# Two of the eight matmul steps of a LoRA sum moved ahead of a transposed tile

## The diff under test

The first two steps of effective A (`a_effective(0)` and `a_effective(1)`) run right behind the first column sum, in banks 4 and 5, which tiles 4 and 5 have not used yet; the other six stay where they were, in banks 2 to 7. ScalarE copies both out (`first_a_out`), into the front half of slot 0, from which the steps have been computed, and tiles 4 and 5 wait for these copies. Part 0's store waits for them alone. The first lora_b load, which fills slot 0, now also waits for the largest value of part 0 and for its store. Part 0's maximum is taken on VectorE ahead of the rounding of tile 7, and steps 0 and 1 of effective B use banks 0 and 1 as soon as these are evicted.

```diff
--- before.py
+++ after.py
@@ -114,8 +114,8 @@
         def head_buf(g):
             return ring32[:, 2 * (g - 2):2 * (g - 1), 1, :, :].rearrange("p g u n -> p g (u n)")
 
-        a_part = halves[4:6] + halves[0:2]
-        b_part = a_part
+        b_part = halves[4:6] + halves[0:2]
+        a_part = [slot(0)[:, 0:D // 2]] + b_part[1:]
         a_rows = slot(2)
         a_f16 = slot(3).bitcast(F16).rearrange("p (h i) -> p h i", h=2)
         bst32 = b_st[:, :, :].rearrange("p g n -> p (g n)").bitcast(F32)
@@ -227,6 +227,7 @@
         pa_full = sem("pa_full")
         pa_act = sem("pa_act")
         pa_dve = sem("pa_dve")
+        first_a = sem("first_a")
         a_peaks = sem("a_peaks")
         ag_dram = [sem(f"ag_dram{n}") for n in range(NBLK)]
         ag_in = sem("ag_in")
@@ -396,6 +397,9 @@
 
             def load_lora_b(c):
                 sp.wait_ge(pa_full, 2 * c + 2)
+                if c == 0:
+                    sp.wait_ge(a_peaks, 1)
+                    sp.wait_ge(ag_dram[0], 16)
                 sp.dma_start(lb_slot(c), lora_b[c]).then_inc(lb_in[c], 16)
 
             def load_gates(b):
@@ -629,8 +633,11 @@
                 load_lora_a(c)
 
             def store_a_part(c):
-                pool.wait_ge(pa_act, c + 1)
-                pool.wait_ge(pa_dve, c + 1)
+                if c == 0:
+                    pool.wait_ge(first_a, 2)
+                else:
+                    pool.wait_ge(pa_act, c)
+                    pool.wait_ge(pa_dve, c)
                 pool.dma_start(ag_rows[:, :, c * NW:(c + 1) * NW],
                                a_part[c].rearrange("p (q i) -> p q i", q=NQ // 2)).then_inc(ag_dram[c], 16)
 
@@ -896,11 +903,15 @@
             def a_eff_out(c):
 
                 act.wait_ge(pa_full, 2 * c + 1)
-                if c < 2:
-                    act.wait_ge(q_rows, SUMS)
+                if c == 1:
                     act.wait_ge(dve_rows, 1)
-                    act.wait_ge(q_turned[4 + c], 16)
+                    act.wait_ge(q_turned[5], 16)
                 act.activation(a_part[c][:, 0:NW], psum[:, 2 * c, :], ACT.Copy).then_inc(pa_act, 1)
+
+            def first_a_out(h):
+
+                act.wait_ge(pa_full, h + 1)
+                act.activation(a_part[0][:, h * NW:(h + 1) * NW], psum[:, PT + h, :], ACT.Copy).then_inc(first_a, 1)
 
             def shared_hi():
 
@@ -918,8 +929,12 @@
             def b_eff_out(c):
 
                 act.wait_ge(be_full, 2 * c + 1)
-                act.wait_ge(ag_dram[c], 16)
-                act.wait_ge(a_peaks, c + 1)
+                if c == 0:
+                    act.wait_ge(q_rows, SUMS)
+                    act.wait_ge(q_turned[4], 16)
+                else:
+                    act.wait_ge(ag_dram[c], 16)
+                    act.wait_ge(a_peaks, c + 1)
                 act.activation(b_part[c][:, 0:NW], psum[:, 2 * c, :], ACT.Copy).then_inc(be_act, 1)
 
 
@@ -940,6 +955,8 @@
             turn_out(3, [0])
             for t in range(PT, TILES):
                 relu_rows(t)
+                if t > PT and t < TILES - 1:
+                    first_a_out(t - PT - 1)
             for b in range(NBATCH):
                 def column(j):
 
@@ -964,7 +981,8 @@
                     for t in range(SUMS):
                         sum_rows(t)
                     for c in range(NBLK):
-                        a_eff_out(c)
+                        if c:
+                            a_eff_out(c)
                         if c < 2:
                             ctx_block(b, 1, [c])
                     ctx_block(b, 1, [2])
@@ -1098,6 +1116,8 @@
                 bank_free(blk(b, 0, j), t)
                 if t == CB and b:
                     pe.wait_ge(col_row, j + 1)
+                if b == 0 and j == 0 and (t == PT or t == PT + 1):
+                    pe.wait_ge(first_a, t - PT + 1)
                 if b == 0 and j == 1:
                     pe.wait_ge(be_dve if t % 2 else be_act, t // 2 + 1)
 
@@ -1107,9 +1127,11 @@
                 pe.wait_ge(gmat_in, 1)
                 if n % 2 == 0:
                     pe.wait_ge(la_in[c], 16)
-                pe.wait_ge(evicted, n + 1)
+                if n >= 2:
+                    pe.wait_ge(evicted, n + 1)
+                bank = n if n >= 2 else PT + n
                 for h in range(2):
-                    last = pe.matmul(psum[:, n, :], g_pad[:, (1 - h) * GQ:(3 - h) * GQ], la_slot(c)[:, 2 * (n % 2) + h, :],
+                    last = pe.matmul(psum[:, bank, :], g_pad[:, (1 - h) * GQ:(3 - h) * GQ], la_slot(c)[:, 2 * (n % 2) + h, :],
                                      start=(h == 0), stop=(h == 1))
                 last.then_inc(pa_full, 1)
 
@@ -1118,7 +1140,10 @@
                 c = n // 2
                 if n % 2 == 0:
                     pe.wait_ge(lb_in[c], 16)
-                pe.wait_ge(pa_dve if n % 2 else pa_act, c + 1)
+                if n >= 2:
+                    pe.wait_ge(pa_dve if n % 2 else pa_act, c)
+                else:
+                    pe.wait_ge(evicted, n + 1)
                 for h in range(2):
                     last = pe.matmul(psum[:, n, :], g_pad[:, (1 - h) * GQ:(3 - h) * GQ], lb_slot(c)[:, 2 * (n % 2) + h, :],
                                      start=(h == 0), stop=(h == 1))
@@ -1168,6 +1193,8 @@
                 for t in range(PT):
                     group1(0, t, 3, True)
                 column_sum(0, 0)
+                for n in range(2):
+                    a_effective(n)
                 pe.wait_ge(pats, 6)
                 for t in range(PT, TILES):
                     tile_start(0, 0, t)
@@ -1175,7 +1202,7 @@
                         group1(0, t, g, True)
                     if t > PT + 1:
                         column_term(0, range(t + 1) if t == PT + 2 else [t])
-                for n in range(8):
+                for n in range(2, 8):
                     a_effective(n)
                 for n in range(8):
                     b_effective(n)
@@ -1612,14 +1639,12 @@
                 if b == 0 and j == 0:
                     for t in range(TILES):
                         evict1(b, j, t)
-                    copy_a(0)
                     ctx_group(b, j + 1, 0)
                     copy_a(1)
                     ctx_group(b, j + 1, 1)
                     copy_a(2)
                     copy_a(3)
                     row_terms(b)
-                    peak_a(0)
                     peak_a(1)
                     peak_a(2)
                     ctx_group(b, j + 1, 2)
@@ -1654,8 +1679,11 @@
 
             def peak_a(c):
 
-                dve.wait_ge(pa_act, c + 1)
-                dve.wait_ge(pa_dve, c + 1)
+                if c == 0:
+                    dve.wait_ge(first_a, 2)
+                else:
+                    dve.wait_ge(pa_act, c)
+                    dve.wait_ge(pa_dve, c)
                 dve.tensor_reduce(AMX[:, c:c + 1], a_part[c], AX.X, ALU.max, apply_absolute_value=True).then_inc(a_peaks, 1)
 
             def peaks_a():
@@ -1669,15 +1697,18 @@
             def copy_a(c):
 
                 dve.wait_ge(pa_full, 2 * c + 2)
-                if c < 2:
+                if c == 1:
+                    dve.wait_ge(q_turned[5], 16)
+                dve.tensor_copy(a_part[c][:, NW:2 * NW], psum[:, 2 * c + 1, :]).then_inc(pa_dve, 1)
+
+            def copy_b(c):
+
+                dve.wait_ge(be_full, 2 * c + 2)
+                if c == 0:
                     dve.wait_ge(q_rows, SUMS)
-                    dve.wait_ge(q_turned[4 + c], 16)
-                dve.tensor_copy(a_part[c][:, NW:2 * NW], psum[:, 2 * c + 1, :]).then_inc(pa_dve, 1)
-
-            def copy_b(c):
-
-                dve.wait_ge(be_full, 2 * c + 2)
-                dve.wait_ge(ag_dram[c], 16)
+                    dve.wait_ge(q_turned[4], 16)
+                else:
+                    dve.wait_ge(ag_dram[c], 16)
                 dve.tensor_copy(b_part[c][:, NW:2 * NW], psum[:, 2 * c + 1, :]).then_inc(be_dve, 1)
 
             def peak_b(c):
@@ -1822,6 +1853,7 @@
             variance([7])
             round1(6)
             scale_row(7)
+            peak_a(0)
             round1(7)
             column_low(0)
             for t in range(SUMS, TILES):
```

More of the change, by code:

```diff
@@ L1671, in copy_a @@
                 dve.wait_ge(pa_full, 2 * c + 2)
-                if c < 2:
-                    dve.wait_ge(q_rows, SUMS)
-                    dve.wait_ge(q_turned[4 + c], 16)
+                if c == 1:
+                    dve.wait_ge(q_turned[5], 16)
                 dve.tensor_copy(a_part[c][:, NW:2 * NW], psum[:, 2 * c + 1, :]).then_inc(pa_dve, 1)
@@ L1679, in copy_b @@
                 dve.wait_ge(be_full, 2 * c + 2)
-                dve.wait_ge(ag_dram[c], 16)
+                if c == 0:
+                    dve.wait_ge(q_rows, SUMS)
+                    dve.wait_ge(q_turned[4], 16)
+                else:
+                    dve.wait_ge(ag_dram[c], 16)
                 dve.tensor_copy(b_part[c][:, NW:2 * NW], psum[:, 2 * c + 1, :]).then_inc(be_dve, 1)
```

## The program it belongs to

```python
def fake_quant(x, scale, zp):
    q = jnp.clip(jnp.round(x / s + z), 0, 255)
    return (q - z) * s

x = x + matmul(fake_quant(layernorm(x)), fake_quant(ctx))     # (2,1024,2048) x (2,2048,2048)
y = layernorm(x)
A_eff = jnp.einsum('bn,nri->bri', gate, lora_A)               # gate (8,16), lora_A (16,32,2048)
B_eff = jnp.einsum('bn,nor->bor', gate, lora_B)               # lora_B (16,2048,32)
Ax = jnp.einsum('bri,bti->btr', A_eff, y_flat)                # y as 8 groups of 256 tokens
delta = jnp.einsum('bor,btr->bto', B_eff, Ax)
Ax_s = jnp.einsum('ri,bti->btr', lora_A_shared, y_flat)
out = x + y @ kernel + bias + delta + jnp.einsum('or,btr->bto', lora_B_shared, Ax_s)
```

## Baseline

| | before |
|---|---|
| median of 3 executions | 1031.1 us (1030.22 to 1031.44) |
| profiled execution, its own time | 1030.27 us |
| span of the profile | 1028.7 us |
| TensorE busy | 991.2 us (96% of the span) |
| VectorE busy | 541.4 us (53%) |
| ScalarE busy | 297.5 us (29%) |
| GpSimd busy | 216.0 us (21%) |
| mean DMA rate | 176 GB/s |

### One profiled run, no edit

How to read it: one execution, slowest core, us unless ns; L and a number is a source line. 1 busy time by engine, 2 the same in 40 slices (tenths; PEclk the granted TensorE clock), 3 DMA queues, 4 the chain that set the end, 5 groups by cost and what they waited for, 6 DMA issues and landing times.

```text
span 1028.7 us, 12034 instructions
## 1 busy us (share of the span) xinstructions
PE 991.2 (96%) x4663; PEld 460.6 (45%) x4663; DVE 541.4 (53%) x771; ACT 297.5 (29%) x214; POOL 216.0 (21%) x228
## 2 busy tenths in 40 slices
PE   3799999899999999999999999999999999999997
PEld 1343444455544444444444444455554444444443
DVE  7866867899554665465313765998251032014001
ACT  5572522363131242142214531364130021012000
POOL 3201100020104015015101643321105005005000
PEclk9999999999999999999999999999999999999999
DMA  8889981689756155446969852778734024014001
GB/s 357 297 246 388 390 296 44 159 166 202 195 198 242 62 194 193 176 151 196 337 171 280 320 203 99 174 126 162 184 125 149 24 106 160 20 41 143 11 32 41
DMA packets 140283, 181.48 MB, mean 176 GB/s; under 512 B 112720, under 2 KB 112976, under 8 KB 127824
## 3 DMA queue, kind: packets, MB, share of 16 engines
q1 hardware_dynamic: 126480, 125.85, 42.0%
q0 software_dynamic: 12608, 50.86, 13.5%
q10 hardware_dynamic: 1152, 4.19, 1.0%
HBM read 124.26 MB, written 29.36 MB: 149 GB/s over the span
## 4 chain that ended last, share of the span: by engine, by line
PE 82%; DVE 10%; DMA 4%; ACT 2%; issue 1%; POOL 0%; DVEq 0%; SPq 0%; ACTq 0%; POOLq 0%
PE psum L1255 19%; PE psum L1257 19%; PE psum L1256 19%; PE psum L1050 18%; PE psum L1278 2%; DMA stage<-in_w 2%; DVE hl L1579 1%; PE psum L1112 1%; DVE ring L1533 1%; DMA stage<-in_ctx_in 1%; DVE stats L1559 1%; PE psum L1267 1%; PE psum L1266 1%; DVE xn L1569 1%; DVE stats L1440 1%
## 5 line engine op out<-in xcount | busy, mean ns | idle before, releaser
L1255 PE MATMUL psum<-ring,lhs 128*128 128x512 f16 x1000 | 379.0, 379 | 0.4 <-DVE ring L1533 0.4
L1256 PE MATMUL psum<-ring,lhs 128*128 128x512 f16 x1000 | 379.0, 379 | 0.0
L1257 PE MATMUL psum<-ring,lhs 128*128 128x512 f16 x1000 | 379.0, 379 | 0.0
L1050 PE MATMUL psum<-ring,lhs 128*128 128x512 bf16 x1024 | 229.8, 384 | 9.6 <-DVE ring L1499 4.0
L1050 PEld LDWEIGHTS psum<-ring,lhs 128*128 128x128 bf16 x1024 | 100.5, 99 | 133.6 <-issue 11.0
L1255 PEld LDWEIGHTS psum<-ring,lhs 128*128 128x128 f16 x1000 | 97.8, 98 | 118.1 <-DVE ring L1533 0.9
L1257 PEld LDWEIGHTS psum<-ring,lhs 128*128 128x128 f16 x1000 | 97.8, 98 | 118.0
L1256 PEld LDWEIGHTS psum<-ring,lhs 128*128 128x128 f16 x1000 | 97.8, 98 | 117.3
L1586 DVE SCALAR_TENSOR_TENSOR x<-psum,sc,x 128x512 f32 (+1 forms) x63 | 44.6, 746 | 200.7 <-PE psum L1267 199.9
L679 POOL TENSOR_TENSOR x<-x,bias_sb 128x512 f32<-128x512 f32 (+1 forms) x64 | 94.1, 1495 | 140.4 <-ACT x L959 113.0
L827 ACT ACTIVATE ring<-stage,sc 128x2048 f16<-128x2048 f32 x32 | 63.7, 2000 | 194.8 <-PE psum L1257 139.8
(11 more groups left out here) (176 smaller groups left out, 686.8 us busy)
## 6 DMA issues: line engine op xcount, KB each, us to landing
stage<-in_w SPq DMA_DIRECT2D x38, 1024.0 KB, 6.3
stage<-in_ctx_in SPq DMA_DIRECT2D x29, 1024.0 KB, 7.8
out<-x POOLq DMA_DIRECT2D x62, 256.0 KB, 3.4
xn<-in_x SPq DMA_DIRECT2D x8, 1024.0 KB, 8.2
x<-in_x POOLq DMA_DIRECT2D x4, 2048.0 KB, 15.1
x<-in_x POOLq DMA_DIRECT2D x7, 1024.0 KB, 13.1
lhs<-in_lora_a POOLq DMA_DIRECT2D x4, 1024.0 KB, 9.4
lhs<-in_lora_b SPq DMA_DIRECT2D x4, 1024.0 KB, 8.9
```

The source lines that it names most:

```text
L1050: last = pe.matmul(psum[:, t, :], lhs_q[:, k, t * P:(t + 1) * P], ring_q[:, g, j % 2, u, :], start=(k == 0), stop=(k == KT - 1 and not by_pe))
L1255: pe.matmul(psum[:, t, :], hi, ring[:, g, 0, u, :], start=(kk == 0), stop=False)
L1256: pe.matmul(psum[:, t, :], hi, ring[:, g, 1, u, :], start=False, stop=False)
L1257: last = pe.matmul(psum[:, t, :], lo, ring[:, g, 0, u, :], start=False, stop=False)
```

## Measured

Change in run time: -0.19%.

| | before | after |
|---|---|---|
| median of 12 executions | 1030.23 us (1028.27 to 1031.44) | 1028.07 us (1025.89 to 1030.52) |
| ratio, 95% interval | | 0.9981 (0.9973 to 0.999) |
| profiled execution, its own time | 1030.27 us | 1030.52 us |
| span of the profile | 1028.7 us | 1028.9 us |

The medians are 2.16 us apart, and the ratio stands for 2.0 us, 1.0 to 2.8 us. The prediction of 1028.8 us started from a median of three, 1031.1 us, which twelve executions put at 1030.2 us; what it says of the change is the 2.3 us. Executions of one kernel spread over 3 to 5 us here, and the one profiled after the change is the slowest of its twelve. Its trace shows what the change moved, and also one way in which the gain gets lost again.

The account below looks back on a forecast made before the run. It took TensorE's idle, half-speed stretch and then the wait for the last context load, with DMA engines full, as the bounds. 1.2 us for the store and about 1.1 us for starved stretches made 2.3 us less: 1028.8 us, range 1027.0 to 1030.9.

Parts of the forecast that it names:

- The sum: At the last context load before the second column sum: 2.3 us sooner, everything behind it shifting by as much.
- 1.2 us for the store: In the load queue: part 0's 0.52 MB store falls into the slack of 67 to 72 us, 1.2 us less.
- the second term: From 76 to 82 us, at 339 GB/s: about 1.1 us less of stretches now starved of requests.
- The starts that it rested on: Ahead of the load queue: part 0's store lands at an estimated 71.5 us, the first lora_b load leaves at 71.4 us.
- The rival in which a late store holds all loads up: Behind the first lora_b load: store lands some 3 us late, end 1032.0 us; no own chance, slower overall 0.09.
- TensorE's lead: At the end of the parts of A: TensorE could be 4.6 us early, but the chain doesn't get that much.
- The step that was missing: In the half-speed stretch, 49.5 to 54.0 us: a busy TensorE should keep the clock high, up to 2.2 us back.
- Everything behind shifts by as much: Behind the last context load: all that follows comes sooner by the same 2.3 us.

## Looking back

### Why the prediction was right

**The main cause.** The start of the second block's column sum waits for the last context load, which stands at the end of a queue of 1 MB loads, and from about 73 us the DMA engines are the limit. Before the change they had moved 61 GB/s from 69 to 70 us and nothing from 70 to 72 us. Part 0's 0.52 MB store (the first two steps of effective A) now goes out at 63.2 us and lands at 71.2 us, so its bytes fill that slack and leave the crowded stretch. With this store moved alone (it carried raw rows of lora_a of the same size), and all of TensorE's work left where it was, the kernel took 1028.39 us against 1030.04 us, 1.65 us less (1.0 to 3.4 us by the ratio's interval), where the whole change gives 2.16 us less (1.0 to 2.8 us). With the whole change and 3.6 us of useless matmuls put back on TensorE the kernel took 1027.23 us, no more than without them. With 1.05 MB of useless stores added it took 1029.36 us, against 1028.12 us for the change alone beside it. Bytes in that stretch count. TensorE's work there doesn't by itself; it counts only by when it lets loads and stores go out. The slack, in windows of the kernel before (the DMA share and the GB/s stand last):

```profile
69.00:70.00 1.00, 1.00 (x4) 0.45 (x3) 0.00 (x0) 0.30 (x1) 0.00 (x0) 1.00 0.18 61
70.00:72.00 2.00, 2.00 (x6) 0.88 (x5) 0.59 (x1) 2.00 (x2) 0.00 (x0) 1.00 0.00 0
```

**The sum.** The prediction was 2.3 us less, by two terms. The first was 1.2 us for the store, from its size at 427 GB/s. With the store moved alone the last context load was converted 1.14 us sooner (94.22 instead of 95.36 us): right. The second was 1.1 us for requests that stand earlier, since 339 GB/s from 76 to 82 us left room (88 GB/s below 427 for 6 us is 1.2 us). After the change this stretch moved 424 GB/s, and with the later lora_b loads held back to about their old times the conversion came 0.9 to 1.45 us later: the size is right in the traces. The reason given, engines starved of requests, is not shown. The DMA share was 1.03 at those 339 GB/s, so the engines counted as busy, and with the loads held back the stretch still moved 403 GB/s; there the stores of the other parts of A went out some 5 us sooner all the same. In the times the second term doesn't show; with the requests held back the kernel took 1028.33 us, 0.2 us from the changed one. In the traces the two terms and the rest make 2.54 to 3.1 us, and the median moved by 2.16 us, as some of it gets lost again (below). That the sum of 2.3 us came so near is in part luck. The prediction gave a chance of 0.57 to a gain of more than 0.2%; the gain is 0.19% by the ratio and 0.21% by the medians, too near that border to say on which side it lies.

**The starts that it rested on.** The store was estimated to land at 71.5 us, with an allowance of 1.4 us for landing that no row gave, and landed at 71.2 us; the first lora_b load was to leave about when it did, at 71.4 us, and left at 71.29 us. The rival in which a late store holds all loads up didn't come about. The Trainium skill, "DMA: Bandwidth & Descriptors", section "Rules for kernel authors", says that spreading DMAs over issuing engines doesn't help bandwidth, because they run on the same 16 DMA engines and interleave. The trace agrees: moving a store of GpSimd's queue made the last load of SyncE's queue land 1.14 us sooner.

**TensorE's lead.** It was to be up to 4.6 us at the end of A: 3.44 us moved and 1.2 us from the clock, capped by tile 7's transpose. It was 5.1 us (76.6 instead of 81.7 us), as A started 1.6 us sooner instead of 1.2: tile 7 was to wait until about 63.09 us, when a lora_a load behind its transpose had gone out, but that load now went out at 62.71 us and tile 7 had started at 62.48 us, ahead of it. That the chain wouldn't get this lead was right: the last context load went out 5.06 us sooner and its conversion began 2.54 us sooner.

**The step that was missing.** The prediction took it that the clock stays high once the idle stretch is filled. There it does: the granted clock is 1.00 from 46 to 58 us, where it was 0.50 from 49.5 to 54 us. But what was taken out of TensorE's way came back as a new wait: with loads as the limit, effective B stops for 3.3 to 3.7 us for its third load. In one profile of the changed kernel the granted clock fell to 0.50 from 86.8 us on, during this wait, and the next four steps took 9.95 us; in the other the wait was as long, the clock stayed at 1.00, and they took 7.13 us. A third profile, of the changed kernel with useless stores added, had a wait of 3.70 us, the clock at 0.50 from 86.2 us on, and 9.75 us. The first has the column sum at 101.13 us and took 1030.52 us, the second has it at 98.27 us and took 1028.14 us. The lower clock had moved to a place where it makes TensorE the chain, the sequence of work that ends last. The steps took 2.8 us longer, and of the column sum's start that cost about 2.3 us, by this estimate: the sum starts 6.0 us behind the start of the last conversion where that is the chain (92.25 and 98.27 us), which from 92.82 us would have been 98.8 us, and it started at 101.13 us. The clock in the slow profile:

```profile
85.00:86.80 1.80, 0.00 (x0) 0.00 (x0) 0.15 (x1) 1.80 (x2) 0.00 (x0) 0.99 1.06 444
86.80:88.00 1.20, 0.12 (x1) 0.12 (x1) 1.17 (x2) 0.78 (x2) 0.00 (x0) 0.50 1.01 423
88.00:91.00 3.00, 3.00 (x4) 1.40 (x5) 2.93 (x4) 0.00 (x0) 0.10 (x1) 0.50 0.99 418
91.00:93.60 2.60, 2.60 (x4) 1.01 (x3) 0.00 (x0) 1.38 (x2) 1.35 (x2) 0.50 0.94 359
93.60:95.40 1.80, 1.80 (x5) 0.76 (x4) 0.96 (x2) 1.31 (x1) 0.00 (x0) 1.00 0.79 303
```

These are windows of the first profile after the change; columns as above, the granted clock is the third number from the end. At its old place it cost little: with useless matmuls in the idle stretch of the kernel before the clock stayed at 1.00, A started 1.0 us and the column sum 0.88 us sooner, and the kernel took 1030.29 us against 1030.05 us, within the spread. The Trainium skill, "TensorE: Matmul & The Clock Gate", section "HAM oscillation — how this bites in real kernels", describes a wait for DMA after which TensorE goes on at the lower clock. Two of the three traces agree (the four steps took 9.95 and 9.75 us instead of 7.13 us), the other doesn't have it at as long a wait.

**Everything behind shifts by as much.** From the column sum's start to the end of the span eight profiles of this study have 926.7 to 928.3 us, whatever lies ahead of it. So the shift is handed on, but with a spread of 1.6 us that is near the gain itself: one profile can't show a gain of this size, and the first one after the change doesn't.

**What stays open.** How the rest of about 0.5 us divides. Earlier requests are worth 0.9 us or more in the traces, and the wait with its lower clock takes back about 2.3 us in an execution that has it; that the second hides the first fits the run with useless matmuls, in which the wait was 0.5 us and the time the lowest (1027.23 us), but in how many executions the clock falls there wasn't measured. The mean clock of a whole execution is known, not its place: of the changed kernel's 24 executions the 8 with a mean of 0.996 or less have a median of 1029.0 us, the 16 above it 1027.7 us. The lower clock would also explain why 1.05 MB more delayed the last conversion by 2.1 to 2.7 us and the kernel by 1.24 us only: with the loads that late the column sum waited for them, lower clock or not (it started at 100.94 us, against 101.13 us in the slow profile without those bytes), so executions that had it lost nothing more. This isn't shown either, as only one execution of each run has a trace. And moving the store alone brought the column sum 1.14 us sooner in the trace but 1.65 us in the times, while keeping the clock up alone brought 0.88 us in the trace and nothing in the times: differences under 1 us between two medians are not resolved here.

### What to carry to other kernels

Where a load queue sets the end, look for bytes in its crowded stretch that could go out in an earlier one with slack, and price them by the rate when crowded: 0.52 MB at 427 GB/s was 1.2 us, and 1.14 us came. Work that is moved away from an engine which only waits for these loads later was worth nothing by itself here; the engine's 5.1 us of lead turned into a wait of 3.3 to 3.7 us. Before work is moved into an idle stretch, ask where the engine will be idle instead, and whether a lower clock there falls on the chain.

### What the runs showed of the hardware

- The granted clock fell to 0.50 in a TensorE wait of 3.34 us in one profile (from 86.8 to 93.6 us) and stayed at 1.00 with a wait of 3.71 us at the same place of the same kernel in the other. With two useless stores added it fell there as well, in a wait of 3.70 us.
- From 76 to 88 us loads and stores of two queues together moved 423 to 424 GB/s, and 444 GB/s for 1.8 us. The Trainium skill, "DMA: Bandwidth & Descriptors", section "Where 436 GB/s comes from", gives 435.2 GB/s as the ceiling of the 16 ports, and about 358 GB/s as the limit that binds between HBM and SBUF. Over 6 us the trace stays under the first, and these loads and stores, which are of the second kind, went 65 GB/s above the second, with one core at work. Why 1.8 us came out above the first no run here tells.
